# A two-layer graph network on one core: ScalarE writes the high halves of the second stage's activations, one vector step leaves the first stage, and the last two blocks are reordered

## The edit

In the second stage, `high` on ScalarE now copies the relu output into the high half of `a1` or `a2`, behind the relus; VectorE's `split` only subtracts. In a steady pass both copies for layer 2's relus stand after layer 1's normalisation, and those for layer 1's relus stand behind each half. In the first stage the step that made `u` is gone: the edge bias is added by a matmul of ones with `bias1`, and hb is made in one step from x1 and PSUM. The ending has a new order on three engines; the last two blocks swap their `a` buffers (`a_of`), and the last relus and splits are taken in quarters.

```diff
-            DD = 12
+            DD = 11
+            FIRST_Z, LATE_Z = 5, 6
+            def a_of(layer, p):
+                if isinstance(p, int) and (layer, p) in ((0, LAST), (1, LAST - 1)):
+                    return (a2, a1)[layer]
+                return (a1, a2)[layer]
...
+                    if k == 0:
+                        pe.matmul(edge_bank(b)[:, 0:D], ones0[:, :], bias1[:, :], start=True, stop=False)
...
                 def last_blocks(path):                     # TensorE
+                    layer2(LAST - 1, 0, 0, KH // 2)
                     turn_h(path, LAST)
+                    layer2(LAST - 1, 0, KH // 2, KH)
                     layer1(LAST, 0)
                     layer1(LAST, 1)
-                    layer2(LAST - 1, 0)
-                    pe.wait_ge(hT_ready, BLOCKS)
+                    layer2(LAST - 1, 1, 0, FIRST_Z)
                     for half in range(2):
                         turn_z(path, 0, LAST, half, (1, LAST - 2))
-                    layer2(LAST - 1, 1)
-                    layer2(LAST, 0)
+                    layer2(LAST - 1, 1, FIRST_Z, KH)
+                    layer2(LAST, 0, 0, LATE_Z)
                     for half in range(2):
                         turn_z(path, 1, LAST - 1, half, (0, LAST))
+                    layer2(LAST, 0, LATE_Z, KH)
                     layer2(LAST, 1)
...
-                    layer3(LAST, 0)
-                    layer3(LAST, 1)
+                    for quarter in range(4):
+                        pe.wait_ge(a_ready[1], 2 * LAST + quarter + 1)
+                        for k in range(2 * quarter, 2 * quarter + 2):
+                            mm = three(...)
...
+                def high(layer, b, half):                  # ScalarE
+                    room(layer, b)
+                    act.wait_ge(relu_out[layer], 2 * b + half + 1)
+                    ks = slice(4 * half, 4 * half + 4)
+                    act.activation(a_of(layer, b)[:, 0, ks, :], aF[layer][:, ks, :], ACT.Copy)\
+                       .then_inc(split_high[layer], 1)
...
                 def iteration(i):                          # ScalarE, steady pass
...
                     if exists(i):
                         deviation(0, i)
                         normalize(0, i)
+                    if exists(i - 1):
+                        high(1, i - 1, 0)
+                        high(1, i - 1, 1)
+                    if exists(i):
                         relu(0, i, 0)
+                        high(0, i, 0)
                         relu(0, i, 1)
+                        high(0, i, 1)
...
-                elif n == 11:
-                    dve.wait_ge(made, at + 9)
-                    ins = dve.scalar_tensor_tensor(u[:, :], x1[par][:, :], eps_t[:, :], tb[:, :], ALU.mult, ALU.add)
                 else:
...
-                    ins = dve.tensor_tensor(hb[par][:, :], edge_bank(b)[:, 0:D], u[:, :], ALU.add)
+                    ins = dve.scalar_tensor_tensor(hb[par][:, :], x1[par][:, :], eps_t[:, :], edge_bank(b)[:, 0:D],
+                                                   ALU.mult, ALU.add)
...
                 def split(layer, b, half):                 # VectorE
...
-                    dve.wait_ge(relu_out[layer], 2 * b + half + 1)
-                    dve.tensor_copy(a[:, 0, ks, :], aF[layer][:, ks, :]).then_inc(split_high[layer], 1)
                     dve.wait_ge(split_high[layer], 2 * b + half + 1)
                     dve.tensor_tensor(a[:, 1, ks, :], aF[layer][:, ks, :], a[:, 0, ks, :].bitcast(F32), ALU.subtract)\
                        .then_inc(a_ready[layer], 1)
...
                 def last_blocks():                         # VectorE
+                    finish1(LAST - 2)
                     h_low(LAST)
-                    finish1(LAST - 2)
+                    finish2(LAST - 2)
+                    stats(1, LAST - 1, 0)
+                    finish3(LAST - 2)
                     stats(0, LAST, 0)
                     stats(0, LAST, 1)
                     scalars(0, LAST)
                     normalize(0, LAST, (1, LAST - 2))
-                    finish2(LAST - 2)
-                    stats(1, LAST - 1, 0)
+                    split(0, LAST, 0)
                     stats(1, LAST - 1, 1)
-                    split(0, LAST, 0)
+                    aggregate(mv[1][:, 0:2], bs[1][:, :, :], ln[1], LN * (LAST - 1) + 2)
                     split(0, LAST, 1)
-                    scalars(1, LAST - 1)
+                    norm_scalars(1, LAST - 1)
...
```

More of the change, by code:

```diff
@@ L283, in gnn_program @@
             tb = sa("tb", [P, D], F32)
-            u = sa("u", [P, D], F32)
+            bias1 = sa("bias1", [128, D], F32R)
             stores_base = nc.sbuf_base
@@ L328, in gnn_program @@
             counted, counts_copied = ma("counted"), ma("counts_copied")
-            DD = 12
+            DD = 11
             DA = 5
-            X_READ, TABLE_MADE, HB_MADE = 4, 10, 12
+            X_READ, TABLE_MADE, HB_MADE = 4, 10, 11
             N_CONST = 16 * 14
@@ L960, in products @@
                         pe.wait_ge(consts, N_CONST)
-                        pe.wait_ge(bias0_ready, 1)
+                        pe.wait_ge(bias0_ready, 2)
                     if k == 0:
@@ L978, in products @@
                         pe.wait_ge(message, NP * (BLOCKS - 1) + b - (BLOCKS - 3) + 1)
+                    if k == 0:
+                        pe.matmul(edge_bank(b)[:, 0:D], ones0[:, :], bias1[:, :], start=True, stop=False)
                     mm = pe.matmul(edge_bank(b)[:, 0:D], sT[:, (KD + k) * P:(KD + k + 1) * P], we2[:, k, :],
-                                   start=(k == 0), stop=(k == KD - 1))
+                                   start=False, stop=(k == KD - 1))
                     if k == KD - 1:
@@ L1166, in layer2 @@
                             pe.wait_ge(a_ready[0], 2 * b + k // 4 + 1)
-                        mm = three(z_of(1, b)[:, n, :], [a1[:, a, k, :] for a in range(2)],
+                        mm = three(z_of(1, b)[:, n, :], [a_of(0, b)[:, a, k, :] for a in range(2)],
                                    [w[:, k, cols] for w in (w2_high, w2_low)], k == KH - 1)
@@ L1193, in layer3 @@
                     for k in range(half * KH // 2, (half + 1) * KH // 2):
-                        mm = three(ps_y[:, 0:D], [a2[:, a, k, :] for a in range(2)],
+                        mm = three(ps_y[:, 0:D], [a_of(1, b)[:, a, k, :] for a in range(2)],
                                    [w[:, k, :] for w in (w3_high, w3_low)], k == KH - 1)
@@ L1316, in last_blocks @@
                         turn_z(path, 1, LAST, half, (1, LAST - 1))
-                    layer3(LAST, 0)
-                    layer3(LAST, 1)
+                    pe.wait_ge(y_open, BLOCKS)
+                    for quarter in range(4):
+                        pe.wait_ge(a_ready[1], 2 * LAST + quarter + 1)
+                        for k in range(2 * quarter, 2 * quarter + 2):
+                            mm = three(ps_y[:, 0:D], [a2[:, a, k, :] for a in range(2)],
+                                       [w[:, k, :] for w in (w3_high, w3_low)], k == KH - 1)
+                    mm.then_inc(y_done, 1)
                 def near_program(path):
@@ L1530, in normalize, with room @@
                                    bias=mv[layer][:, 4:5], scale=mv[layer][:, 3:4]).then_inc(zn_ready[layer][0], 1)
+                def room(layer, b):
+                    if a_of(layer, b) is not (a1, a2)[layer]:
+                        if layer == 0:
+                            act.wait_ge(y_done, LAST - 1)
+                        else:
+                            act.wait_ge(z_done[1], 2 * LAST)
+                    elif layer == 0:
+                        wait(act, z_done[1], 2 * b)
+                    else:
+                        wait(act, y_done, b)
                 def relu(layer, b, half):
@@ L1595, in late_iteration, with last_relu @@
                         finish_std(i - 2, 1)
+                def last_relu():
+                    for k in range(KH):
+                        if k % 4 == 0:
+                            act.wait_ge(turned2[1], 2 * LAST + k // 4 + 1)
+                        ins = act.activation(aF[1][:, k, :], ps_tr[:, k // 4, (k % 4) * P:(k % 4 + 1) * P], ACT.Relu,
+                                             bias=be2[:, k:k + 1], scale=g2[:, k:k + 1])
+                        if k % 2 == 1:
+                            ins.then_inc(relu_out[1], 1)
                 def open_last(n):
@@ L1606, in last_blocks @@
                     finish_std(LAST - 2, 0)
+                    finish_std(LAST - 2, 1)
                     deviation(0, LAST)
@@ L1609, in last_blocks @@
                     open_last(0)
+                    relu(0, LAST, 0)
+                    high(0, LAST, 0)
+                    relu(0, LAST, 1)
+                    high(0, LAST, 1)
                     open_last(1)
-                    relu(0, LAST, 0)
-                    relu(0, LAST, 1)
-                    finish_std(LAST - 2, 1)
```

(58 more changed lines are left out.)

## The computation

```python
# x: 3125 x 256; src, dst: 53125 edges sorted by dst, self loops included; edge_attr_64: 53125 x 64
def L0(x, src, dst, w, W1, b1, W2, b2):
    nb = segment_sum(w[:, None] * x[src], dst)
    out = x @ W1.T + b1 + (nb + nb * x) @ W2.T + b2
    out = where(out >= 0, out, 0.2 * out)
    return out / max(norm(out, axis=1), 1e-12)

def L1(x, src, dst, ea, eps, ...):            # H = 1024
    # edges plus one more self loop per node with zero attributes
    e = relu(ea @ ee_w1 + ee_b1) @ ee_w2 + ee_b2
    h = (1 + eps) * x + segment_sum(x[src] + e, dst)
    h = relu(ln(h @ w1 + b1) * g1 + be1)       # 256 -> 1024
    h = relu(ln(h @ w2 + b2) * g2 + be2)       # 1024 -> 1024
    y = h @ w3 + b3                            # 1024 -> 256
    return relu(ln(x + y) * bn_g + bn_b)

x = ln(x + L0(x, src, dst, edge_weight, ...))
return ln(x + L1(x, src, dst, edge_attr_64, ...))
```

## Where the time went without the edit

| what | value |
|---|---|
| median of three runs | 1193.21 us (1190.28 to 1194.29) |
| profiled execution, its own time | 1190.12 us |
| span of its trace | 1188.3 us |
| mean granted TensorE clock | 0.986 |
| busy, whole span | TensorE 1104.8, VectorE 956.1, ScalarE 632.4, GpSimd 838.2 us |

### One profiled run, no edit

One profiled execution on the slowest core, in us unless ns is written; L12 is line 12 of the kernel. 1 busy time (PEld: TensorE's weight loads), 2 busy tenths in 40 slices (PEclk: granted clock), 3 DMA queues, 4 the chain that ended last, 5 costly groups with the idle time before them and its releaser, 6 DMA issues.

```text
span 1188.3 us, 21531 instructions
## 1 busy us (share of the span) xinstructions
PE 1104.8 (93%) x5709; PEld 924.2 (78%) x5709; DVE 956.1 (80%) x2782; ACT 632.4 (53%) x1526; POOL 838.2 (71%) x859
## 2 busy tenths in 40 slices
PE   6998998999999999898789999999999999999986
PEld 4776877777677677776578888888888888888875
DVE  6888989999989989989677777777777777778755
ACT  4666656656656656665533455345544544554453
POOL 7777777777777777778677667767776777777600
PEclk9999999999999999999799999999999999999998
DMA  7456676676676555555867767777777777777700
GB/s 200 138 159 179 193 196 191 183 205 191 182 198 177 166 166 173 175 163 176 256 196 220 212 201 208 211 209 204 204 212 207 207 209 210 204 206 209 215 28 16
DMA packets 100813, 221.45 MB, mean 186 GB/s; under 512 B 19335, under 2 KB 50945, under 8 KB 100738
## 3 DMA queue, kind: packets, MB, share of 16 engines
q0 software_dynamic: 53408, 164.16, 49.2%
q1 hardware_dynamic: 47330, 56.46, 15.6%
HBM read 203.71 MB, written 16.83 MB: 186 GB/s over the span
## 4 chain that ended last, share of the span: by engine, by line
PE 51%; DVE 20%; DMA 12%; POOL 6%; issue 6%; ACT 5%; DVEq 0%; POOLq 0%; ACTq 0%; SPq 0%
PE ps_z L1146 28%; DMA raw<-in_x,src_all 11%; PE ps_s L1129 9%; DVE msg L1771 6%; PE ps_y L1146 6%; DVE msg L1777 5%; POOL raw L770 5%; PE ps_tr L1213 4%; DVE oh L134 3%; ACT msg L1398 2%; ACT msg L1401 2%; PE ps_e L920 1%; ACT aF L1540 1%; PE ps_sum L925 1%; DVE x L1823 1%
## 5 line engine op out<-in xcount | busy, mean ns | idle before, releaser
L824 POOL DMA_INDIRECT grow<-table_dram,src_all x410 | 402.1, 981 | 160.5 <-issue 104.0
L770 POOL DMA_INDIRECT raw<-in_x,src_all x399 | 397.1, 995 | 121.6 <-issue 103.3
L1398 ACT ACTIVATE msg<-raw,w_sb 128x256 fp32r<-128x256 f32 x416 | 199.3, 502 | 139.8 <-DMA raw<-in_x,src_all 124.5
L1146 PE MATMUL ps_z<-w_high,a 128*128 128x512 f32 x784 | 251.9, 393 | 1.9 <-DVE a L2045 1.9
L925 PE MATMUL ps_sum<-msg,oh 128*128 128x512 f32 x464 | 227.8, 491 | 19.5 <-DVE msg L1777 18.6
L920 PE MATMUL ps_e<-we,attr 65*128 65x256 f32 x832 | 223.9, 390 | 6.9 <-DVE msg L1777 4.7
L1771 DVE SCALAR_TENSOR_TENSOR msg<-raw,w_sb,msg 128x256 fp32r<-128x256 f32 x416 | 183.4, 479 | 50.4 <-ACT msg L1401 49.7
L134 DVE TENSOR_SCALAR oh<-lane,rel 128x128 fp32r<-128x128 f32 x919 | 208.1, 298 | 0.1
L920 PEld LDWEIGHTS ps_e<-we,attr 65*128 65x128 f32 x832 | 155.0, 194 | 44.5 <-issue 20.3
L927 PE MATMUL ps_sum<-msg,oh 128*128 128x512 f32 x464 | 184.2, 397 | 0.0
L1146 PEld LDWEIGHTS ps_z<-w_high,a 128*128 128x128 f32 x784 | 147.3, 188 | 31.8 <-issue 2.3
(11 more groups left out here) (138 smaller groups left out, 1433.9 us busy)
## 6 DMA issues: line engine op xcount, KB each, us to landing
attr<-in_attrT SPq DMA_DIRECT2D x50, 192.0 KB
grow<-table_dram,src_all POOLq DMA_INDIRECT x410, 3.7
table_dram<-table SPq DMA_DIRECT2D x25, 256.0 KB, 2.3
raw<-in_x,src_all POOLq DMA_INDIRECT x399, 3.2
w_raw<-in_m_w SPq DMA_DIRECT2D x12, 512.0 KB, 6.2
attr<-in_attrT SPq DMA_DIRECT2D x24, 160.0 KB, 3.2
xs<-in_x SPq DMA_DIRECT2D x25, 128.0 KB
xTb<-in_xT SPq DMA_DIRECT2D x25, 128.0 KB, 2.7
```

What stands on the lines that cost most here:

```text
L770: pool.indirect_dma_start(out=raw[:, j, :], out_offset=None, in_=x, in_offset=bass.IndirectOffsetOnAxis(ap=src_all[:, q * TILES + j:q * TI ...
L824: pool.indirect_dma_start(out=grow[:, j, :].bitcast(F32), out_offset=None, in_=table_dram, in_offset=bass.IndirectOffsetOnAxis(ap=src_all[ ...
L1146: mm = pe.matmul(acc, left[a], right[b], start=False, stop=stop and a == 1, skip_group_check=True)
L1398: act.activation(msg[:, j, 0, 0:D], raw[:, j, :], ACT.Copy, scale=w_sb[:, tile_cols(n, j)])
```

## Forecast, written ahead of the run

TensorE was taken to bound mid stage 2, with a VectorE-ScalarE loop almost as long. The sum was 1193.2 + 15.7 (steady passes) - 0.5 (transition) - 4.4 (ending) = 1204 us, range 1188 to 1210.

## Timing with the edit

Run time went up by 0.66%.

The changed kernel takes 1200.61 us (median of 10, 1197.56 to 1202.19). The kernel before, in runs on the same chip, takes 1192.05 us (median of 10, 1190.02 to 1194.58). The ratio is 1.0066, with a 95% interval of 1.0053 to 1.0078: slower by about 0.66%, some 8 us. The profiled execution took 1200.68 us, its span is 1198.9 us.

What follows compares the result with a forecast made beforehand.

Steps and rivals of the forecast that it cites:

- a loop through ScalarE and VectorE: Mid stage 2: loop almost as long as TensorE's work; four 128x512 copies per pass on ScalarE, about 0.60 us each, lengthen it.
- +1.2 us in the loop: Steady pass, layer 1: eight relus grow from 2.90 to about 4.2 us, so the second subtraction starts 1.2 us later.
- 0.46 us of slack: Steady pass: layer-2 statistics wait 0.41 us for TensorE, and perhaps 0.05 us more at the turn.
- +15 to +16 us: Stage 2: about 0.7 us lost per pass over 22 steady passes.
- forecast 0.3: Steady pass: two copies ahead, with ScalarE idle only 0.81 us there, start the layer-1 relus about 0.3 us later.
- The prediction's other side: Stage 2: copies overlap relus or unseen slack exists; TensorE stays bound, only the ending counts, about 1188.5 us; faster: 0.15.
- -0.5 us for leaving out u's step: First stage: VectorE regains about 0.4 us per block, but back-to-back gathers leave only -0.5 us, at the transition.
- Forecast -4.4 us: Ending: earlier layer-2 work fills 1.1 and 0.9 us, earlier last a1 split removes 1.9, quarters some 0.5; about -4.4 us.

## Looking back

### Why the prediction was right on the direction and the main cause, and close on the total by luck

**Main cause, as predicted.** The prediction said that the copies put on ScalarE lengthen a loop through ScalarE and VectorE (layer-1 relus, splits, h, finish work and one-hots, layer-2 statistics, normalised z, turn on TensorE) that was almost as long as TensorE's pass. That is what happened. With all casts back on VectorE up to pass 23 and the rest of the change kept, a steady pass fell from 23.88 to 23.39 us (23.37 before the change), and the kernel from 1.0066 to 0.9979 of the time of before. With every copy left on ScalarE and only a 0.6 us VectorE step moved out of that loop, a pass fell to 23.54 us. A load on ScalarE as such would not have let that pass shrink. The 22 steady passes at +0.51 us are 11 us, more than the whole net loss of 8.

**What made it so.** VectorE lost 41.8 us of work between 650 and 1135 us (365.76 to 323.93) and gained nothing, since the casts' time turned into waits for ScalarE (42.3 us of them between 700 and 1000 us, up to 1.4 us each, where it waited 8.0 us for the relus before). On VectorE a cast of 128x512 took 0.43 us, and the first of layer 1's two lay in the shadow of the next four relus; on ScalarE the copy takes 0.63 us, about 0.54 of it ahead of the next relus. The Trainium skill, in "VectorE: DVE Perf Modes", section "Mode 2×_2P — use both read ports for one tensor", says that a copy within SBUF, even in fp32, runs at two elements a cycle on VectorE, and an operation on two tensors can't. The trace agrees: 0.43 us for the cast, 0.69 us for the subtraction of the same shape. So the change moved the cheap half of the split.

**The loop's growth was over-sized.** The prediction had +1.2 us in the loop, less 0.46 us of slack, so about 0.7 us a pass and +15 to +16 us. Both terms were off. Measured was +0.13 us ahead of the layer-1 relus (5.18 to 5.31 us from layer 2's relus to layer 1's; forecast 0.3, but two copies in a row take 1.14 us and the first starts 0.68 us after the normalisation, under its 0.78), and +0.90 us from there to the second subtraction (3.46 to 4.36). Against these 1.03 us stood 0.50 us before the statistics (11.23 to 10.73) and 0.15 us from the statistics to the next relus (3.50 to 3.35). That leaves 0.38 us for the shorter of two kinds of pass, of 23.75 us; with the longer kind, of 23.92 us, whose extra 0.17 us is not broken down here, the mean is +0.51 us, or +11 us over 22 passes.

**A second limit was not seen.** The prediction's other side, that TensorE stays the bound and only the ending counts (1188.5 us), could not have come true by a shorter loop alone. The copies for layer 2 also hold back TensorE itself: layer 3's first weight load comes 1.24 us after layer 1's turn begins, not 1.05, because it needs the first subtraction, which now waits for ScalarE's copy. With these copies alone on ScalarE a pass took 23.56 us and the kernel 1.0030 of before; with layer 1's alone, 23.76 us and 1.0022.

**The first passes were left out.** The sum counted the 22 steady passes only. From h of block 0 to h of block 3 the traces show 75.77 us after against 72.62 before, +3.15 us, of which the last 0.50 is the first steady pass. Of the other 2.65 us, 1.80 came in pass 1 (20.44 to 22.24 us between two h), where the layer-2 copies stand ahead of layer 1's square root. With all casts back on VectorE that step was 20.43 us again, with layer 1's copies alone on ScalarE 20.47, with layer 2's alone 21.34. The remaining 0.85 us, from block 0 to block 1, is less than that step varies among the eight traces of this case, before, after and six variants (26.28 to 28.56 us).

**The first stage was probably signed wrongly.** The prediction counted -0.5 us for leaving out u's step, because gathers are issued back to back. They are, and VectorE's saved 0.4 us per block bought nothing that a run shows. But two pairs of kernels that differ only in this step gave 0.33% and 0.11% to the side with the step in. The second alone is inside its intervals; the mean, 0.22% with an interval of about 0.17 either way, is an estimate of +2.6 us for leaving the step out. The transition behind the gathers is shorter without it, as predicted (h of block 0 comes 29.2 to 29.9 us after the last gather against 30.3 to 30.8), but the gathers themselves ended later. The size is unsure: among the five traces without the step, whose first stages run the same code, the last gather ended anywhere from 547.6 to 552.4 us. Why is open.

**The ending was right in size.** Forecast -4.4 us; the traces show 48.54 to 43.69 us, -4.85. TensorE no longer waits for the last h and its transposed form (1.1 and 0.9 us), its wait for layer 1's last split fell from 1.9 to 0.7 us, and the stretch from the last turn to the last output became 0.46 us shorter (11.97 to 11.51). These named terms make 3.7 us; the rest is not broken down here. The new ending alone, on the kernel before, shortened its own stretch by 4.25 us in the trace and gave 0.9946 (0.9930 to 0.9963) of the time, which is 6.4 us less with an interval from 4.4 to 8.4.

**The total.** 1204 us came close to 1200.61 by luck, because errors of both signs cancelled. Against the traces the steady passes were forecast 4.45 us too dear (15.7 against 11.25) and the ending 0.45 us too dear, while 2.65 us of the first passes and 2.05 us up to h of block 0 (-0.5 against +1.55) were missing: a forecast of +10.8 us beside +10.6 in the spans. The medians differ by only 8.6 us, because the profiled execution of before was 1.9 us under its own median; another 1.2 us come from the median of before, 1193.21 us when the sum was made and 1192.05 us beside the changed kernel.

### What to carry to other kernels

An engine that is busy three quarters of the time is not thereby the one to relieve: ask which of its idle time lies in the loop that sets the period. Work moved from a waiting engine into the gap of another lengthens the loop when producer and consumer sit on both sides of it. Here the loop had about 0.65 us of spare time per pass, 0.41 of it one wait ahead of one instruction, and what the move cost beyond that showed up in every pass. Idle time of the weight loads is not the loss either: with layer 1's copies alone on ScalarE it was 10.7 us between 700 and 1000 us, more than the 9.5 with all copies there, though the passes were shorter. Measure a bundle's parts apart: the ending alone was worth 4.3 us by its trace and 6.4 by the medians, and was hidden under the copies.

### What the runs showed of the hardware that was not expected

- The first stage's 399 gathers took 994, 995 and 997 ns on the mean in the three traces with u's step on VectorE, and 1000, 1000, 1002, 1008 and 1012 ns in the five without it. The last gather ended at 545.2 to 546.9 us against 547.6 to 552.4 us. Each trace is one execution, so this is a correlation, and no run shows what links the two.
- Two limits that each bind alone do not add: 0.19 us per pass for layer 2's copies, 0.39 us for layer 1's, 0.51 us for both.
